# Causal mask added by VectorE on the way from PSUM to SBUF, with transposes of nothing before the first products and four projection units ahead of the first scores

## The edit

The four mask products per slot go. In self-attention VectorE adds the mask to the scores as it moves them from PSUM to the SBUF buffer of the probabilities, counts `masked_ok`, and the row maxima and the exponentials read that buffer. The next scores wait for `masked_ok` instead of the exponentials. TensorE runs 42 transposes of the identity before the first real work and 12 before the first projection. QK units (0, 1) and (0, 5), with their splits, move ahead of the first scores; the table of units is shifted to match, and the splits left in slots go behind the evictions of the slot's front units. A fill of zeros moves from slot 2 to slot 7.

```diff
-        prologue = add(("X", 0, 0), ("X", 0, 1), ("QK", 0, 0), ("QK", 0, 4))
+        prologue = add(("X", 0, 0), ("X", 0, 1), ("QK", 0, 0), ("QK", 0, 4), ("QK", 0, 1), ("QK", 0, 5))
 
         placed = [
-            ([("QK", 0, 1), ("QK", 0, 5)], []),
-            ([("QK", 0, 2), ("QK", 0, 6)], [("V", 0, 0)]),
-            ([("QK", 0, 3), ("QK", 0, 7)], []),
-            ([("V", 0, 1)], [("X", 1, 0), ("X", 1, 1)]),
-            ([("QK", 1, 0), ("QK", 1, 4)], [("QK", 1, 1)]),
-            ([("QK", 1, 5), ("QK", 1, 2)], [("QK", 1, 6)]),
-            ([("O", 0, 0)], []),
-            ([("QK", 1, 3), ("QK", 1, 7)], []),
+            ([("QK", 0, 2), ("QK", 0, 6)], []),
+            ([("QK", 0, 3), ("QK", 0, 7)], [("V", 0, 0)]),
+            ([("V", 0, 1)], []),
+            ([("X", 1, 0), ("X", 1, 1)], [("QK", 1, 0)]),
+            ([("QK", 1, 4), ("QK", 1, 1)], [("QK", 1, 5)]),
+            ([("QK", 1, 2), ("QK", 1, 6)], [("QK", 1, 3)]),
+            ([("O", 0, 0)], [("QK", 1, 7)]),
...
-        SPLIT_SLOT = {0: (1, 3), 1: (4, 5), 3: (6,), 4: (7,)}
+        SPLIT_SLOT = {0: (4, 5), 3: (6,), 4: (7,)}
...
                 for j in range(4):
-                    src = score_ap(n)[:, j, :]
+                    src = (probs_of(n) if n < NSELF else score_ap(n))[:, j, :]
...
             def rowmax(n):
                 dve.wait_ge(scores_ok, n + 1)
-                own(nc.vector.tensor_reduce(mx[:, :], score_ap(n), AX.X, ALU.max))
+                if n < NSELF:
+                    if n >= 2:
+                        dve.wait_ge(tp_ok, n - 1)
+                    nc.vector.tensor_tensor(probs_of(n), score_ap(n), mask[:, :, :], ALU.add).then_inc(masked_ok, 1)
+                    dve.wait_ge(masked_ok, n + 1)
+                own(nc.vector.tensor_reduce(mx[:, :], probs_of(n) if n < NSELF else score_ap(n), AX.X, ALU.max))
...
             unit_low(("QK", 0, 4))
+            self_low(1)
+            unit_low(("QK", 0, 5))
+            self_low(3)
...
             def scores(n):
-                if n > 0:
-                    pe.wait_ge(exp_ok, n)
+                if 0 < n <= NSELF:
+                    pe.wait_ge(masked_ok, n)
...
-                    for j in range(4):
-                        nc.tensor.matmul(bank[j][0:T, 0:T], identr[:, :], maskr[:, 0, :], start=True, stop=False)
                     for j in range(4):
                         head = slice(32 * j, 32 * j + 32)
                         last = nc.tensor.matmul(bank[j][0:T, 0:T], qk[p % 2][head, g, T * i:T * (i + 1)],
-                                                qk[p % 2][head, NG + g, T * i:T * (i + 1)], start=False, stop=True)
+                                                qk[p % 2][head, NG + g, T * i:T * (i + 1)], start=True, stop=True)
...
+            def idle(n):
+
+                for _ in range(n):
+                    nc.tensor.transpose(bank[4][:, 0:128], ident[:, :], ident[:, :])
+
+
+            pe.wait_ge(ident_ok, 1)
+            idle(42)
             for u in prologue:
+                if u == ("QK", 0, 0):
+                    idle(12)
                 unit(u)
```

More of the change, by code:

```diff
@@ L82, in decoder_layer @@
         bout = sb("bout_bc", [T, D])
-        identr = sb("identr", [T, T], F32R)
+        cursor[0] += size([T, T])
         mask_at = cursor[0]
-        maskr = sb("maskr", [T, 4, T], F32R)
+        mask = sb("mask", [T, 4, T])
         mask_end = cursor[0]
@@ L88, in decoder_layer @@
         ident = sb("ident", [128, 128])
-        maskf = at("maskf", [T, 4, T], F32, probs_at)
         bqk = sb("bqk", [128, 8])
@@ L245, in decoder_layer @@
         split_lo = sem("split_lo")
-        consts_ok = sem("consts_ok")
+        masked_ok = sem("masked_ok")
         stats_ok = sem("stats_ok")
@@ L446, in decoder_layer @@
             ctx_pieces(b)
-        FIRST = {2: (2, 4), 5: (4, 6), 12: (6, 8)}
+        FIRST = {2: (2, 4), 6: (4, 6), 12: (6, 8)}
         SECOND = {20: (0, 4), 28: (4, 6), 35: (6, 8)}
         SPLIT_ORDER = (0, 2, 1, 3, 4, 5, 6, 7)
-        SPLIT_SLOT = {0: (1, 3), 1: (4, 5), 3: (6,), 4: (7,)}
+        SPLIT_SLOT = {0: (4, 5), 3: (6,), 4: (7,)}
         piece_slot = dict(zip((17, 18, 20, 21, 22, 23, 24, 25, 26, 27), range(10)))
@@ L612, in _ @@
             sp.wait_ge(zero_in, 64)
-            sp.wait_ge(scores_ok, NSELF)
+            sp.wait_ge(masked_ok, NSELF)
             sp.dma_start(gw[:, :, :], gw_d.rearrange("p (k e) -> p k e", k=KD)).then_inc(gate_in, 16)
@@ L680, in _ @@
                                         base=0, pattern=[[-1, 128]], channel_multiplier=1))
-            own(nc.gpsimd.memset(maskf[:, :, :], 0.0))
-            nc.gpsimd.affine_select(out=maskf[:, :, :], in_=maskf[:, :, :], compare_op=ALU.is_ge, fill=MASKED,
+            own(nc.gpsimd.memset(mask[:, :, :], 0.0))
+            nc.gpsimd.affine_select(out=mask[:, :, :], in_=mask[:, :, :], compare_op=ALU.is_ge, fill=MASKED,
                                     base=0, pattern=[[0, 4], [-1, T]], channel_multiplier=1).then_inc(ident_ok, 1)
@@ L856, in _ @@
             unit_high(("QK", 0, 0))
+            self_high(1)
+            unit_high(("QK", 0, 1))
+            self_high(3)
             for n, (front, keys, behind) in enumerate(slots):
@@ L869, in _ @@
                 exps(n)
+                for u in front:
+                    unit_high(u)
                 for i in SPLIT_SLOT.get(n, ()):
                     self_high(i)
-                for u in front:
-                    unit_high(u)
                 if n > 0:
@@ L1114, in _ @@
             dve.wait_ge(ident_ok, 1)
-            nc.vector.tensor_copy(identr[:, :], ident[0:T, 0:T])
-            nc.vector.tensor_copy(maskr[:, 0, :], maskf[:, 0, :]).then_inc(consts_ok, 1)
             self_low(0)
@@ L1146, in _ @@
                 rowmax(n)
+                if n == 1:
+                    dve.wait_ge(const_in, 16 * 6)
+                if s > 0 and x3_row(s - 1) is not None:
+                    third_low(x3_row(s - 1))
+                later_units(front)
                 for i in SPLIT_SLOT.get(n, ()):
                     self_low(i)
-                if n == 1:
-                    dve.wait_ge(const_in, 16 * 6)
                 for norms, at0 in ((FIRST, 0), (SECOND, B)):
@@ L1155, in _ @@
                             normalise(at0 + norms[n][0] + i)
-                if s > 0 and x3_row(s - 1) is not None:
-                    third_low(x3_row(s - 1))
-                later_units(front)
                 if s > NG and s % NG == 1:
@@ L1180, in _ @@
                     variance(*SECOND[n + 1])
-                if n == 2:
+                if n == 7:
                     nc.vector.memset(zeros[:, :], 0.0).then_inc(zero_made, 1)
@@ L1455, in scores @@
                     unit_done(pe, ("QK", p, NG + g))
-                    if n == 0:
-                        pe.wait_ge(consts_ok, 1)
-                    for j in range(4):
-                        nc.tensor.matmul(bank[j][0:T, 0:T], identr[:, :], maskr[:, 0, :], start=True, stop=False)
                     for j in range(4):
@@ L1467, in scores @@
                     unit_done(pe, ("K", b, g))
+                    if n > NSELF:
+                        pe.wait_ge(exp_ok, n)
                     for j in range(4):
```

## What the kernel has to compute

```python
    qkv = jnp.einsum('bsd,ed->bse', x, w_qkv) + b_qkv
    ...
    scores = jnp.einsum('bhqd,bhkd->bhqk', q, k) / math.sqrt(Hd)
    causal = jnp.triu(jnp.full((S, S), -jnp.inf, dtype=scores.dtype), k=1)
    scores = scores + causal[None, None]
    attn = jax.nn.softmax(scores, axis=-1)
    out = jnp.einsum('bhqk,bhkd->bhqd', attn, v)
```

## Where the time went without the edit

| | |
|---|---|
| time, median of 3 runs | 645.72 us (644.32 to 647.83) |
| the profiled execution's own time | 651.25 us |
| its span, first to last instruction | 649.1 us |
| busy: TensorE / weight loads / VectorE / ScalarE / GpSimd | 584.1 / 471.4 / 449.8 / 351.6 / 99.8 us |
| mean granted TensorE clock | 0.951 |
| share of the chain that ended last | PE 61%, DVE 15%, ACT 8%, issue 8% |
| mask products (line 1459) | 128, in slots from 17.6 to 205.9 us |

### Profiler output for the unedited kernel

How to read it: one execution, slowest core, us unless ns; L and a number is a source line. 1 busy time by engine, 2 the same in 40 slices (tenths; PEclk the granted TensorE clock), 3 DMA queues, 4 the chain that set the end, 5 groups by cost and what they waited for, 6 DMA issues and landing times.

```text
span 649.1 us, 12827 instructions
## 1 busy us (share of the span) xinstructions
PE 584.1 (90%) x4507; PEld 471.4 (73%) x4507; DVE 449.8 (69%) x959; ACT 351.6 (54%) x976; POOL 99.8 (15%) x130
## 2 busy tenths in 40 slices
PE   3988999989889998999999999997689999999980
PEld 3867787878777786878888877774568777777760
DVE  4468467577565775658686777767538699898945
ACT  3444444555555555456566655556421588888820
POOL 1111002000000000000010100004200334444410
PEclk9989899999998998999999999997796999999996
DMA  8430001022120110010111100004766113232347
GB/s 270 116 108 13 1 1 48 3 64 99 57 70 4 34 56 24 24 50 24 51 29 44 53 21 2 2 2 148 309 250 269 50 51 107 87 105 93 109 143 265
DMA packets 16408, 52.81 MB, mean 81 GB/s; under 512 B 3066, under 2 KB 3066, under 8 KB 15202
## 3 DMA queue, kind: packets, MB, share of 16 engines
q1 hardware_dynamic: 10158, 30.65, 13.4%
q0 software_dynamic: 5632, 20.62, 9.9%
q10 hardware_dynamic: 564, 0.82, 0.4%
HBM read 40.03 MB, written 12.06 MB: 80 GB/s over the span
## 4 chain that ended last, share of the span: by engine, by line
PE 61%; DVE 15%; ACT 8%; issue 8%; DMA 2%; POOL 2%; ACTq 1%; DVEq 1%; SPq 0%; POOLq 0%
PE bank L1398 36%; PE scores L1398 7%; PE bank L1493 6%; PE bank L1523 4%; PE scores L1470 4%; ACT probs L826 3%; DVE rowmax L1083 2%; DVE probs L1092 2%; ACT w_0hi L909 1%; PE scores L1459 1%; PE scores L1462 1%; ACTq L586 1%; DVE x_res L1376 1%; DVE xnT_lo L1064 1%; DMA sums<-results_by_choice 1%
## 5 line engine op out<-in xcount | busy, mean ns | idle before, releaser
L826 ACT ACTIVATE probs<-scores,negmax 100x100 f32<-100x100 f32 (+1 forms) x256 | 112.3, 452 | 90.7 <-DVE negmax L1086 90.7
L818 ACT ACTIVATE probsT<-bank 128x400 f32<-128x400 f32 (+1 forms) x128 | 61.5, 512 | 47.2 <-PE bank L1493 47.1
L1083 DVE TENSOR_REDUCE rowmax<-scores 100x4 f32<-100x400 f32 (+1 forms) x64 | 71.2, 1112 | 9.3 <-PE scores L1470 5.8
L1092 DVE TENSOR_SCALAR probs<-probs,rowrec 100x100 f32<-100x100 f32 (+1 forms) x256 | 74.9, 357 | 2.3
L1398 PE MATMUL bank<-cx,xwk 128*128 128x362 f32 x384 | 72.7, 339 | 1.8 <-DVE xwk L1127 1.8
L1398 PE MATMUL bank<-xwv,cx 128*128 128x512 f32 (+1 forms) x288 | 73.4, 404 | 0.0
L1493 PE MATMUL bank<-ident,probs 100*128 100x100 f32 (+2 forms) x512 | 62.1, 254 | 10.7 <-ACT probsT L818 9.6
L1493 PEld LDWEIGHTS bank<-ident,probs 100*128 100x128 f32 (+2 forms) x512 | 55.6, 148 | 19.8 <-issue 10.6
L1398 PEld LDWEIGHTS bank<-cx,xwk 128*128 128x128 f32 x384 | 63.9, 192 | 2.5 <-issue 2.3
L1398 PEld LDWEIGHTS bank<-xwv,cx 128*128 128x128 f32 (+1 forms) x288 | 50.6, 182 | 15.9 <-issue 3.6
L826 ACT ACTIVATION_READ_ACCUMULATOR probs<-scores,negmax 100x1 f32 x256 | 51.9, 203 | 0.0
(11 more groups left out here) (248 smaller groups left out, 1282.4 us busy)
## 6 DMA issues: line engine op xcount, KB each, us to landing
raw<-in_w SPq DMA_DIRECT2D x8, 1024.0 KB, 10.5
stage<-in_ctx POOLq DMA_DIRECT2D x16, 362.0 KB, 3.3
raw<-in_w SPq DMA_DIRECT2D x8, 512.0 KB, 9.1
sums<-results_by_choice SPq DMA_DIRECT2D x8, 512.0 KB, 6.7
rows_by_choice<-xn_late SPq DMA_DIRECT2D x16, 200.0 KB
araw<-in_wqk SPq DMA_DIRECT2D x4, 512.0 KB, 7.7
x_res<-in_x SPq DMA_DIRECT2D x1, 1200.0 KB
araw<-in_wv SPq DMA_DIRECT2D x2, 512.0 KB, 9.5
```

The source lines that it names most:

```text
L818: nc.scalar.activation(PT[n % 2][0:kc, c, :], ring_bank(ci)[0:kc, 0:4 * T], ACT.Copy).then_inc(pt_hi, 1)
L826: last = nc.scalar.activation(probs_of(n)[:, j, :], src, ACT.Exp, bias=nb[:, j:j + 1], scale=SCALE, accum_out=rs[:, n % 2, j:j + 1])
L1083: own(nc.vector.tensor_reduce(mx[:, :], score_ap(n), AX.X, ALU.max))
L1092: last = nc.vector.tensor_scalar(probs_of(n)[:, j, :], probs_of(n)[:, j, :], rr[:, n % 2, j:j + 1], None, ALU.mult)
```

## A guess before measuring

The prediction took TensorE to bound the self-attention. Mask products leaving it (14.7 us) and a faster start (4 us) made 18.7 us less; with about 4 us given back, it forecast 631 us, range 624 to 640.

## Measured

Change in run time: +2.4%.

The changed kernel took 660.43 us (659.23 to 662.05, 4 runs) against 645.48 us (644.32 to 647.83, 4 runs): ratio 1.0237, 95% interval 1.0194 to 1.0281. It is 15 us slower, where 631 us was forecast.

What follows compares the result with a forecast made beforehand.

Steps and rivals of the forecast that it cites:

- TensorE sets the pace; 14.7 us leave it and shorten the kernel: Self-attention: mask products start 0.46 us before the scores in each of 32 slots; removing them from busy TensorE saves 14.7 us.
- The add fits in VectorE's idle time: Self-attention slots: VectorE's added pass, 0.53 us each, fits its idle time, taking it to some 31 of 40 us.
- The 17 us: VectorE's added pass over 100x400 from PSUM, summed over 32 slots, about 5 us per 40 us.
- the longer way to the probabilities: Scores to probabilities in each slot: lengthened by the add, but transposes come almost a slot later and next scores are released earlier.
- the sum: Whole kernel: 14.7 us from mask products plus 4 us from the start, 18.7 us less, with about 4 us given back.
- The start brings 4 us: Kernel start: idle transposes raise TensorE's pace, about 2.7 us less, and splits run beside the projections; 4 us taken together.
- A lower granted clock under denser work: TensorE under denser work: a lower granted clock, 0.91 in one of two stretches, shares the about 4 us given back.
- the 4 us given back: Whole kernel: about 4 us deducted from the saving for waits on the busier VectorE and a lower granted clock.
- The other side: Self-attention slots: VectorE's order sets them, all 17 us land on the path, about 655 us; chance of slower 0.04.

## Afterwards

### Why the prediction was wrong

**The main cause.** The add of the mask stands in a loop in which VectorE, ScalarE and TensorE take turns: row maximum, exponentials, copy of the transposes (behind the exponentials in ScalarE's queue), value products and projections, eviction, normalising, next maximum. What is put ahead of the maximum lengthens the turn wherever TensorE has idle time in it. The kernel before with nothing but the mask moved to VectorE took 657.5 us, against 643.8 us with no mask at all: 13.7 us for the add in its place, together with exponentials that read its result from SBUF. The same kernel without mask, with an operation of the same 0.57 us behind the release of the exponentials, took 646.3 us: 2.5 to 3.4 us for the same work beside the loop. The new table, prologue, splits and idle transposes, with the mask left on TensorE, took 651.0 us, 4.3 us more than the kernel before: the smaller cause.

**"TensorE sets the pace; 14.7 us leave it and shorten the kernel."** This is the step that failed first. TensorE was busy 38 and 39.5 of 40 us, but in most slots it was in series with the two others, and its small idle times stood at the handovers. Taking the four mask products of each slot out, with nothing in their place, brought 3.0 us (646.7 to 643.8 us), a fifth of the 14.7. The step holds only where no idle time is left: in a stretch of three slots in which TensorE was busy 17.14 of 17.19 us the add cost 0.03 us, and in five later slots, in which TensorE was busy 25.7 of 30.6 us, it cost 0.74 us a slot. Busy time of over 90% in the mean of 40 us did not show that an engine's work was worth its length.

**"The add fits in VectorE's idle time."** Its length was read well: 0.57 us where 0.53 was taken from the nearest row. The Trainium skill, page "VectorE: DVE Perf Modes", section "The TRN2 errata — SBUF-src ops pay a fixed extra latency per instruction", gives (N + 151) / 0.96 ns for an add of two fp32 tensors, checked there at 512 and 2048 elements; by it 400 elements take an estimated 574 ns, and the trace agrees, with 0.57 us. The 17 us were put at 5 us per 40, but 32 slots take about 200 us, so it is some 3 per 40: VectorE went from 25.3 and 26.2 to 28.4 and 29.9 us, not to 31. The idle time was the step that failed: VectorE was free 14 of 40 us, but behind the release of the exponentials, not ahead of it. The prediction said that the longer way to the probabilities holds up no one, since the transposes come almost a slot later and the scores are released earlier. The scores indeed start earlier, but TensorE then waits at the value products for ScalarE: 14.8 us from 60 to 214 us, where it had waited 0.2 us there and 2.6 us at the scores.

**A cost that was not in the sum.** The exponentials read SBUF instead of PSUM, and the mean of one went from 343 to 367 ns; four with their sums took about 0.15 us more, inside the same loop. The Trainium skill, page "VectorE: DVE Perf Modes", in the same section, gives ScalarE a fixed part of 224 cycles with the source in SBUF and 172 in PSUM; at the 1.2 GHz of the same table the difference is an estimated 43 ns. The trace agrees, with about 40 ns from the start of one exponential to that of the next, and in sign alone with 24 ns in the mean length of one.

**"The start brings 4 us."** The pace came as forecast, the time did not stay. The idle transposes brought the first products to nearly twice the pace, 0.117 us for 200 columns against 0.227, but that paid for two more units ahead of the first scores, which came no earlier; splits of 2.36 us still stood behind the first exponentials, now those of V. The maximum of slot 2 came 4.1 us earlier, and by slot 5 all of it was given back; with the mask left on TensorE 1.8 us were left there, and lost by slot 9. The new table gives slots 2 and 3 one V unit and two short transposing units, while VectorE is busy with statistics, splits and normalising; TensorE was busy 2.1 of 8 us there, and the granted clock was then 0.50 to 0.53 from 40 to 52 us, 1.2 GHz. With the two transposing units moved to slot 2 behind its V unit, and the mask on TensorE, that stretch was at 0.73 to 1.00, and the kernel took 647.2 us instead of 651.0. That gap is thus the likely cause, shown by the traces more than by the times, which are not clear of noise against each other. A second cause is possible beside it: four small operations of VectorE ahead of the maximum take 1.8 to 2.7 us instead of 0.82 while GpSimd works, in three slots with the new table and in two with the old one.

**"A lower granted clock under denser work."** Part of the 4 us given back was for that. The traces show the low clock behind idle stretches: in the kernel before the 0.91 comes from 64 to 68 us at 0.50, behind 4 us in which TensorE was busy 1.8. The mean clock fell from 0.951 to 0.941 in the changed kernel, whose work was less dense.

**The other side.** The prediction named its rival: VectorE's order sets the slots and the add lands on the path, about 655 us. That was the mechanism, at a chance of 0.04. Its own terms, 645.7 + 17 - 4, make 659 us and not 655, and 659 is near the measured 660.4 in part by luck: the mask cost 10.8 us net where it had 17, and the start and table lost 4.3 us where it had a gain of 4.

### What to carry to other kernels

Before moving work to a less busy engine, ask at which point of its order the work will stand: ahead of a release that others wait for it can cost its full length in each turn (0.74 us a slot here, unless TensorE had no idle time left), and behind it the same work may be nearly free. A busy share over 90% in a loop of handovers doesn't say what an engine's work is worth; leaving the work out in one run does. When units are shifted to an earlier slot, look at which slot becomes empty: here the idle time was paid once as a wait and again as half clock behind it.

### What the runs showed of the hardware

- TensorE's granted clock fell to 0.50 after a stretch with little work (busy 2.1 of 8 us from 36 us in the changed kernel) and stood there until 53 us, although TensorE was busy without a break from 46 us on. From 54 us it was 1.00 again.
- In the traces of both kernels the granted clock reads 1.00 from the first microsecond, although the first projections of the kernel before run at half the pace: 0.227 us for 200 columns, and from 12 to 16 us 21 products against 38 in the changed kernel. At the start the pace is read from the products, not from the clock row.
- Four small operations of VectorE that take 0.82 us took 2.65 us beside two adds of GpSimd. Timeline of the changed kernel without any mask, VectorE and then GpSimd:

```profile
36.48 2.65 DVE L1094 TENSOR_SCALAR probs<-probs,rowrec 100x100 f32<-100x100 f32 x4
```

```profile
35.98 2.72 POOL L687 TENSOR_TENSOR x_res<-x_res,bout_bc 100x512 f32<-100x512 f32 x2 [6.88 <-DVE xn L1035]
```

The Trainium skill, page "SBUF — State Buffer", section "SBUF: two separate sides", says that the pair of ports which VectorE, in a two-port mode or with two inputs in SBUF, shares with GpSimd is an exclusive lock, held for a whole instruction. The trace agrees in that VectorE's stretch ended 0.4 us behind GpSimd's, at 39.1 and 38.7 us; in which mode VectorE's operations ran, and which operation held the lock, no run here shows.
